# A tenth embedding table by one-hot products instead of gathers, for three of four batch tiles

## What was changed

The table of 1250 rows that comes first in the list is put last among the gathered ones. Tile 0 still gathers it (group of one); for tiles 1 to 3 it is looked up in ten row chunks and three bf16 parts, in products of 384 columns. Its ids and its table (128 x 1280 fp32) are loaded behind the ninth table's and ahead of the tower's weights. VectorE makes ten one-hot blocks and two subtractions ahead of its first fold; TensorE does ten products before the first gram unit, ten before the third and ten before the fourth; ScalarE copies the result once. Tiles 1 to 3 have four groups instead of five, which leaves 65 gathers and moves the later groups' transposes and copies in the program.

```diff
+    PART_TABLE = GATHERED[-1]
+    WIDE = tables[PART_TABLE].shape[0] // RP
+    PART_X = NX
+    FROM = 1
-    ALL = [(t, g) for t in range(TILES) for g in range(NG)]
+    IN_TILE = [NG if t < FROM else NG - 1 for t in range(TILES)]
+    ALL = [(t, g) for t in range(TILES) for g in range(IN_TILE[t])]
+    PB = (TILES - FROM) * TB
...
+            sp.wait_ge(ids_half_ready, IN_THREE.index(PART_X - NSTAGE) + 1)
+            sp.dma_start(ids_row[PART_X % NSTAGE][:, 0:PB],
+                         ids_t_dram[PART_TABLE:PART_TABLE + 1, BATCH - PB:].broadcast_to((RP, PB)),
+                         ).then_inc(ids_row_in[PART_X % NSTAGE], 16)
+            sp.wait_ge(rest_ready, IN_THREE.index(PART_X - NSTAGE) + 1)
+            sp.wait_ge(looked_up, PART_X - NSTAGE + 1)
+            sp.dma_start(table[PART_X % NSTAGE][:], tables[PART_TABLE].rearrange("(p c) d -> p (c d)", c=WIDE),
+                         ).then_inc(table_in[PART_X % NSTAGE], 16)
             sp.dma_start(w1_pairs[:], w1_pairs_dram.rearrange("(c k) n -> k c n", c=CH)).then_inc(tower_in, 16)
...
+            def copy_part():
+
+                act.wait_ge(part_done, 1)
+                nc.scalar.copy(feat_t[:, FROM:, :, :, NGF - 1].rearrange("d t q s -> d t s q"),
+                               across[1][:, 0:PB].rearrange("d (t s q) -> d t s q", s=SG, q=NQ)).then_inc(part_copied, 1)
...
             copy_group(9)
             copy_first(0, 2)
-            copy_group(10)
+            copy_part()
             copy_first(0, 3)
...
+            def columns_part():
+                n = IN_THREE.index(PART_X)
+                dve.wait_ge(wide_ready, 2)
+                dve.wait_ge(ids_half_ready, n + 1)
+                dve.wait_ge(looked_up, IN_THREE[n - 2] + 1)
+                for c in range(WIDE):
+                    nc.vector.tensor_scalar(part_onehot[:, c, :], ids_half[n % 2][:, 0:PB], wide_no[:, c:c + 1], None,
+                                            ALU.is_equal).then_inc(onehot_ready, 1)
+
+            def split_part():
+                n = IN_THREE.index(PART_X)
+                dve.wait_ge(table_in[PART_X % NSTAGE], 16 * (PART_X // NSTAGE + 1))
+                words = table[PART_X % NSTAGE][:]
+                nc.vector.tensor_tensor(rest[n % 2][:], words, top_half(words), ALU.subtract).then_inc(rest_ready, 1)
+                dve.wait_ge(rest_ready, n + 1)
+                nc.vector.tensor_tensor(low[n % 2][:], rest[n % 2][:], top_half(rest[n % 2][:]),
+                                        ALU.subtract).then_inc(low_ready, 1)
+
+            dve.wait_ge(wide_ready, 1)
+            nc.vector.tensor_copy(wide_no[:], wide_int[:]).then_inc(wide_ready, 1)
+            columns_part()
+            split_part()
...
+            def product_part(c, words, start, stop):
+                return nc.tensor.matmul(across[1][:, 0:PB], words[:, c * D:(c + 1) * D], part_onehot[:, c, :],
+                                        start=start, stop=stop)
...
-            pe.wait_ge(group_copied, NG)
+            part_top()
+            pe.wait_ge(group_copied, IN_TILE[0])
             gram_unit(0, 0)
             turn_group(8)
             gram_unit(0, 1)
             turn_group(9)
+            part_rest()
             gram_unit(0, 2)
-            turn_group(10)
+            part_low()
             gram_unit(0, 3)
 
             layer1_bottom(0, range(O1))
-            pe.wait_ge(group_copied, 2 * NG)
+            pe.wait_ge(group_copied, sum(IN_TILE[:2]))
+            pe.wait_ge(part_copied, 1)
             gram_unit(1, 0)
...
             layer2(2, range(O1))
-            turn_group(18)
-            layer1_bottom(3, range(0, OB))
-            turn_group(19)
-            layer1_bottom(3, range(OB, O1))
-
-            pe.wait_ge(group_copied, 4 * NG)
+            turn_group(16)
+            layer1_bottom(3, range(O1))
+
+            pe.wait_ge(group_copied, len(ALL))
             for u in range(UNITS):
                 gram_unit(3, u)
```

More of the change, by code:

```diff
@@ L13, in split_tables @@
     looked_up = fit[:LOOKED_UP]
-    return [i for i in range(len(rows)) if i not in looked_up], looked_up
+    others = [i for i in range(len(rows)) if i not in looked_up]
+    part = min(others, key=lambda i: rows[i])
+    return [i for i in others if i != part] + [part], looked_up
 def dlrm_tower_kernel(nc, split, r_t_dram, ids_dram, ids_t_dram, tables, w1_pairs_dram, w1_bottom_dram, b1_dram, w2_dram,
@@ L63, in dlrm_tower_kernel @@
     NG = len(GROUPS)
-    ALL = [(t, g) for t in range(TILES) for g in range(NG)]
+    IN_TILE = [NG if t < FROM else NG - 1 for t in range(TILES)]
+    ALL = [(t, g) for t in range(TILES) for g in range(IN_TILE[t])]
+    PB = (TILES - FROM) * TB
     EARLY = NX - 1
     IN_TWO = [x for x in range(NX) if x % 3 == 2]
-    IN_THREE = [x for x in range(NX) if x % 3 != 2]
+    IN_THREE = [x for x in range(NX) if x % 3 != 2] + [PART_X]
     WAKE = 6
@@ L99, in dlrm_tower_kernel @@
         h2 = sb("h2", [TB, H2])
-        weighed = sb("weighed", [TB, H2])
         y_col = sb("y_col", [TB, TILES])
@@ L107, in dlrm_tower_kernel @@
         row_no = sb("row_no", [RP, CHUNKS])
+        wide_int = sb("wide_int", [RP, WIDE], i32)
+        wide_no = sb("wide_no", [RP, WIDE])
         first_ids = sb("first_ids", [1, BATCH], i32)
@@ L111, in dlrm_tower_kernel @@
         act_warm = sb("act_warm", [128, 1])
-        zeros = sb("zeros", [128, BANK], fp16)
+        zeros = packed[:].rearrange("b k f -> b (k f)").bitcast(fp16)[:, 0:BANK]
         NSTAGE = 3
-        table = [sb(f"table{i}", [RP, CHUNKS * D]) for i in range(NSTAGE)]
-        rest = [sb(f"rest{i}", [RP, CHUNKS * D]) for i in range(2)]
-        low = [sb(f"low{i}", [RP, CHUNKS * D], bf16) for i in range(2)]
+        table = [sb(f"table{i}", [RP, (WIDE if i == PART_X % NSTAGE else CHUNKS) * D]) for i in range(NSTAGE)]
+        rest = [sb(f"rest{i}", [RP, (WIDE, CHUNKS)[i] * D]) for i in range(2)]
+        low = [sb(f"low{i}", [RP, (WIDE, CHUNKS)[i] * D], bf16) for i in range(2)]
         ids_half = [sb(f"ids_half{i}", [RP, BATCH], fp16) for i in range(2)]
@@ L122, in dlrm_tower_kernel @@
         onehot = [sb(f"onehot{i}", [RP, CHUNKS, BATCH], bf16) for i in range(2)]
+        part_onehot = onehot[0][:].rearrange("p c b -> p (c b)")[:, 0:WIDE * PB].rearrange("p (c b) -> p c b", b=PB)
         turn = [ctx.enter_context(nc.psum_tensor(f"turn{i}", [128, BANK], fp32)) for i in range(2)]
@@ L155, in dlrm_tower_kernel @@
         high_beside = sem("high_beside")
+        wide_ready = sem("wide_ready")
+        part_done = sem("part_done")
+        part_copied = sem("part_copied")
         low_two_ready = sem("low_two_ready")
@@ L200, in load_table @@
                 source = tables[LOOKUPS[x]].rearrange("(p c) d -> p (c d)", c=CHUNKS)
-                sp.dma_start(table[x % NSTAGE][:], source).then_inc(table_in[x % NSTAGE], 16)
+                sp.dma_start(table[x % NSTAGE][:, 0:CHUNKS * D], source).then_inc(table_in[x % NSTAGE], 16)
             def load_ids(x):
@@ L212, in _ @@
             sp.dma_start(table[0][:, 0:PART * D], first[:, 0:PART * D]).then_inc(first_part_in, 16)
-            sp.dma_start(table[0][:, PART * D:], first[:, PART * D:]).then_inc(table_in[0], 16)
+            sp.dma_start(table[0][:, PART * D:CHUNKS * D], first[:, PART * D:]).then_inc(table_in[0], 16)
             for x in range(1, NSTAGE):
@@ L253, in _ @@
                            channel_multiplier=CHUNKS).then_inc(ident_ready, 1)
+            nc.gpsimd.iota(wide_int[:], pattern=[[1, WIDE]], base=0,
+                           channel_multiplier=WIDE).then_inc(wide_ready, 1)
             nc.gpsimd.affine_select(out=second[0:FP], in_=second[0:FP], compare_op=ALU.is_gt, fill=0.0, base=0,
@@ L286, in take_high @@
                     act.wait_ge(looked_up, IN_TWO[n - 1] + 1)
-                nc.scalar.copy(high[:], table[x % NSTAGE][:]).then_inc(high_ready, 1)
+                nc.scalar.copy(high[:], table[x % NSTAGE][:, 0:CHUNKS * D]).then_inc(high_ready, 1)
                 act.wait_ge(high_ready, n + 1)
@@ L324, in relu1, with halve_part @@
                 last.then_inc(h1_act, 1)
+            def halve_part():
+                n = IN_THREE.index(PART_X)
+                act.wait_ge(ids_row_in[PART_X % NSTAGE], 16 * (PART_X // NSTAGE))
+                act.wait_ge(onehot_ready, CHUNKS * (IN_THREE[n - 2] + 1))
+                nc.scalar.copy(ids_half[n % 2][:, 0:PB], ids_row[PART_X % NSTAGE][:, 0:PB]).then_inc(ids_half_ready, 1)
+            def copy_part():
+                act.wait_ge(part_done, 1)
+                nc.scalar.copy(feat_t[:, FROM:, :, :, NGF - 1].rearrange("d t q s -> d t s q"),
+                               across[1][:, 0:PB].rearrange("d (t s q) -> d t s q", s=SG, q=NQ)).then_inc(part_copied, 1)
             def halve_first():
@@ L338, in _ @@
                     prepare(x + 2)
+                if x + 2 == NX:
+                    halve_part()
                 for k in groups_after(x):
@@ L358, in _ @@
             copy_first(1, 2)
```

(79 more changed lines are left out.)

## What the kernel has to compute

```python
e = jnp.stack([tbl_0[ids[:, 0]], ..., tbl_25[ids[:, 25]]], axis=1)       # 512 x 26 x 128, fp32
all_emb = jnp.concatenate([r_bottom_output[:, None, :], e], axis=1)      # 27 features
gram = jnp.einsum('bfd,bgd->bfg', all_emb, all_emb)
z = gram[:, triu_i, triu_j]                                              # 351 pairs of each sample
h = jnp.concatenate([z, r_bottom_output], axis=1)                        # 479
h = jnp.maximum(h @ W_top1 + b_top1, 0.0)                                # 512
h = jnp.maximum(h @ W_top2 + b_top2, 0.0)                                # 256
y = h @ W_top3                                                           # 1
```

## Baseline

| | us |
|---|---|
| median of 3 runs (110.00 to 110.56) | 110.31 |
| profiled execution, its own time | 109.94 |
| span from its first to its last instruction | 108.2 |
| PE busy (share of the span) | 94.8 (88%) |
| GpSimd busy | 69.2 (64%) |
| VectorE busy | 63.3 (58%) |
| ScalarE busy | 44.6 (41%) |
| gathers on the chain that ended last | 61% of the span |
| idle TensorE before the first gram, at 53.23 | 0.67 |
| idle VectorE before its first fold, at 54.71 | 4.40 |
| ScalarE's copy of a group of four, of a group of one | 1.13, 0.39 |
| start of the last tile's gram | 93.54 |

### One profiled run, no edit

One profiled execution on the slowest core, in us unless ns is written; L12 is line 12 of the kernel. 1 busy time (PEld: TensorE's weight loads), 2 busy tenths in 40 slices (PEclk: granted clock), 3 DMA queues, 4 the chain that ended last, 5 costly groups with the idle time before them and its releaser, 6 DMA issues.

```text
span 108.2 us, 3394 instructions
## 1 busy us (share of the span) xinstructions
PE 94.8 (88%) x1468; PEld 64.8 (60%) x1472; DVE 63.3 (58%) x151; ACT 44.6 (41%) x72; POOL 69.2 (64%) x78
## 2 busy tenths in 40 slices
PE   5997999999999999999797499899669897937991
PEld 2133446854547645468576389788658695824870
DVE  3099999999996999995022521842136504017222
ACT  5410374490857433934774107433520450502020
POOL 5778778677777787778777777777777776000000
PEclk9999999999999999999999999999999999999999
DMA  1989783993672799992112222112221111000000
GB/s 21 239 262 375 263 297 109 275 341 99 94 297 73 253 315 258 266 281 63 48 55 61 65 56 58 48 48 62 65 55 48 55 48 56 23 0 6 0 0 1
DMA packets 7344, 13.63 MB, mean 126 GB/s; under 512 B 2531, under 2 KB 3303, under 8 KB 7330
## 3 DMA queue, kind: packets, MB, share of 16 engines
q1 hardware_dynamic: 5154, 8.96, 26.9%
q0 software_dynamic: 2176, 4.46, 14.6%
HBM read 13.41 MB, written 0.00 MB: 124 GB/s over the span
## 4 chain that ended last, share of the span: by engine, by line
POOL 61%; issue 21%; PE 8%; DMA 4%; DVE 3%; POOLq 1%; ACT 0%
POOL raw L265 61%; PE acc L628 2%; DMA raw<-in_tbl,ids_all 2%; PE four_banks L595 2%; DMA ids_all<-in_ids 2%; PE four_banks L645 2%; POOLq L77 1%; DVE pairs L471 1%; DVE packed L474 1%; DVE gram L451 1%; ACT gram L317 0%; PE acc L618 0%; DVE weighed L464 0%; PE four_banks L604 0%; PE turn L585 0%
## 5 line engine op out<-in xcount | busy, mean ns | idle before, releaser
L265 POOL DMA_INDIRECT raw<-in_tbl,ids_all x68 | 67.7, 996 | 21.2 <-issue 20.4
L308 ACT COPY feat_t<-turn 128x512 f32<-128x512 f32 (+1 forms) x20 | 18.3, 936 | 7.9 <-PE turn L585 7.9
L301 ACT COPY feat_t<-acc 128x512 f32<-128x512 f32 x9 | 9.6, 1072 | 21.6 <-PE acc L557 16.3
L413 DVE TENSOR_SCALAR onehot<-ids_half,row_no 128x512 bf16<-128x512 f16 x48 | 15.2, 387 | 4.3 <-ACT ids_half L331 3.4
L595 PE MATMUL four_banks<-feat_t 128*27 128x27 f32 x1024 | 12.8, 192 | 5.6 <-issue 4.7
L451 DVE COPY_PREDICATED gram<-second,four_banks 128x104 f32<-128x104 int32 x16 | 4.5, 283 | 22.3 <-ACT gram L317 19.8
L595 PEld LDWEIGHTS four_banks<-feat_t 128*27 128x27 f32 x1024 | 10.7, 104 | 8.2 <-issue 5.7
L585 PE MATMUL turn<-ident,raw 128*128 128x128 f32 x68 | 11.0, 279 | 2.0 <-DMA raw<-in_tbl,ids_all 1.9
L628 PE MATMUL acc<-pairs_t,w_pairs 126*128 126x128 f32 x96 | 12.4, 277 | 0.0
L557 PE MATMUL acc<-onehot,rest 128*128 128x512 bf16 x47 | 11.1, 379 | 0.7 <-DVE rest L430 0.7
L557 PE MATMUL acc<-onehot,table 128*128 128x512 bf16 x47 | 11.6, 391 | 0.1
(11 more groups left out here) (55 smaller groups left out, 86.4 us busy)
## 6 DMA issues: line engine op xcount, KB each, us to landing
table<-in_tbl SPq DMA_DIRECT2D x8, 512.0 KB, 4.9
ids_row<-in_ids_t SPq DMA_DIRECT2D x8, 256.0 KB, 5.4
raw<-in_tbl,ids_all POOLq DMA_INDIRECT x68, 3.8
w_pairs<-in_w_pairs SPq DMA_DIRECT2D x1, 756.0 KB
table<-in_tbl SPq DMA_DIRECT2D x2, 256.0 KB, 2.7
w<-in_W_top SPq DMA_DIRECT2D x1, 512.0 KB
bottom_t<-in_r_t SPq DMA_DIRECT2D x1, 256.0 KB, 8.5
w_bottom<-in_w_bottom SPq DMA_DIRECT2D x1, 256.0 KB
```

The costliest lines, as they stand in the source:

```text
L265: nc.gpsimd.indirect_dma_start(out=raw[:, t, f - 1, :], out_offset=None, in_=tables[i], in_offset=bass.IndirectOffsetOnAxis(ap=ids_all[:, ...
L301: nc.scalar.copy(feat_t[:, :, :, :, NGF + x].rearrange("d t q s -> d t s q"), acc[x % 2][:].rearrange("d (t s q) -> d t s q", t=TILES, s=S ...
L308: nc.scalar.copy(feat_t[:, t, :, :, fs[0]:fs[-1] + 1].rearrange("d q s f -> d f s q"), turn[k % 2][:, 0:len(fs) * TB].rearrange("d (f s q) ...
L413: nc.vector.tensor_scalar(columns_of[:, c, :], ids[:], row_no[:, c:c + 1], None, ALU.is_equal).then_inc(onehot_ready, 1)
```

## A guess before measuring

TensorE, no longer the gathers, was to bound the last gram. Added work 4.4 - gather waits 1.9 + last copy 0.2 - pauses 1.4 = +1.3 us gave 111.6 us, range 109.0 to 113.4, with 0.62 for slower.

## On the chip

Run time went up by 3.2%.

The changed kernel takes 114.20 us (113.17 to 114.88) against 110.29 us before, a ratio of 1.032 with a 95% interval of 1.025 to 1.040: slower by 3.9 us, outside the predicted range of 109.0 to 113.4. A ratio compares those executions of each kernel that lie within 1.5% of its fastest.

A forecast was written before the change was run, and what follows sets the result against it.

The forecast's parts named there:

- The bound: Before the last gram: gathers alone would allow it near 90.8 instead of 93.54, but TensorE would start it 2.7 us late.
- The products: On TensorE after the ninth lookup: thirty products, 162 ns each, take 4.9 us; with three transposes gone, 4.4 us are added.
- What pays for them: On TensorE: gather waits take up 1.9 us, pauses inside gram units shrink about 1.4; the longer last copy adds 0.2.
- The wait for the weights: Before the first gram: weights queued behind 640 KB land near 53; the 0.67 us wait there is not counted.
- The gathers: On GpSimd: three gathers fewer bring the last one's landing from 92.69 to about 88.94.
- VectorE: Before the first folds: 6 us of one-hots and subtractions in 4.4 us idle delay them, mostly covered by product phases.
- Behind the last gram: After the last gram starts: nothing changes.

The follow-up runs named there:

- before, with the late weights alone: Kernel before with 640 KB that nobody reads loaded after the seventh lookup, ahead of the tower's weights; ratio 1.029, median 114.14 us.
- before, with the late weights, their wait moved: Kernel before with that unread 640 KB load, three engines' wait for the weights moved to first use; 110.37 us at clock 1.00, otherwise 112.08 to 113.14.

## Looking back

### Why the kernel became slower, and where the prediction missed

The main cause is the stretch between the lookups of the nine tables and the first gram unit. The profile of the changed kernel has that unit start at 57.45 us where it started at 53.23, 4.2 us later, and the span grew by 4.4. The 4.2 are three terms: TensorE waits 1.5 us longer for the tower's weights (2.18 us of idle time instead of 0.67), the ten products of the tenth table's upper part come in (1.7 us at full clock), and most of them run at half the clock behind the idle stretch (1.0 us more). From the first gram unit to the last tile's gram the distance hardly changed, except where 27 of the 30 products were left out:

| kernel | first gram | last gram | between |
|---|---|---|---|
| before | 53.23 | 93.54 | 40.31 |
| changed | 57.45 | 97.62 | 40.17 |
| changed, wait for the weights moved to their first use | 55.12 | 95.35 | 40.23 |
| the same with 3 of 30 products | 53.87 | 92.84 | 38.97 |
| changed, wait filled with ten products of zeros | 57.26 | 97.45 | 40.19 |
| changed, wait filled with six | 56.73 | 96.93 | 40.20 |
| before, with the late weights alone | 55.79 | 96.35 | 40.56 |
| before, with the late weights, their wait moved | 53.36 | 93.96 | 40.60 |

Step by step:

- **The bound: right.** The forecast was that the three gathers saved would not show, since TensorE would come to the last group later than the gathers. The chain of waits went from 61% gathers to 83% TensorE, and the last gather started at 88.19 while the transposes that need it ran at 95.88. With 27 of the 30 products left out (and the wait moved) the ratio to the kernel before fell from 1.014 to 0.986, and the intervals (1.008 to 1.021 and 0.969 to 1.003) do not overlap: the products had no room.
- **The products: nearly right in size.** 162 ns each were forecast; ten in a row took 1.72 us at full clock, 172 ns each, which makes 0.3 us over thirty.
- **What pays for them: the sum nearly right, in part by luck.** Between the first gram and the last (without the ten products ahead of the first) the forecast comes to -0.3 us and the traces to -0.14. The twenty products there cost 3.45 us, and the waits for gathers vanished as forecast (1.87 us); the transposes took 0.45 us less and the wait for the last copy 0.24 us more, about as forecast too. The pauses inside gram units with no semaphore behind them fell from 3.12 us (0.73, 1.46 and 0.93) to 1.57 (0.26 and 1.31), 1.55 us less where 1.4 were forecast; but the gram's own products took 0.73 us longer between them, and 0.80 us longer in the run with the moved wait, whose clock stayed at 1.00. So pauses and gram products together gave back 0.8 us and not 1.4. That the sum came out even so is due to terms that the forecast did not have: the tower's products and the transposes of the pairs took 0.70 us less.
- **The wait for the weights: the step that failed first.** The prediction had seen that the weights queue behind a new load of 640 KB, and put their landing near 53, so that it would cost nothing beyond the 0.67 us of idle time that stood there before. The last of the traffic moved between 54.0 and 54.5, and TensorE started at 54.71. The rate was not the miss: 2.4 MB from 42.2 to 53 are 222 GB/s, and 2.48 MB from 43.4 to 54.5 are 223. The start was: the lookup that frees the buffer ended at 42.2, the load was issued at 42.43, and its first bytes moved about a microsecond later. A term of 1.5 us was set to zero, with no room for an error of 0.3 us in the landing. Moving the wait to the weights' first use, nothing else, took the ratio from 1.032 to 1.014, 2.0 us, with intervals that do not overlap; the median of all executions fell by 1.3 us, from 114.20 to 112.89. The three of its ten executions with a granted clock of 1.00 took 111.14 to 112.15 us, about the 111.6 that were forecast for the changed kernel.
- **The granted clock: the step that was missing.** The sum held no term for slow products behind 2.2 us of idle TensorE. The granted clock was at 0.50 from 56 to 58, and the ten products took 2.74 us instead of 1.72. With products of zeros in the wait they took 1.72 again. Of four executions of the changed kernel the one with a granted clock of 1.00 took 113.17 us, 0.2 us inside the predicted range, and the three with 0.985 on average 114.43: it took the late weights and the slow products together to leave the range. Weight loads of the slow products begin at 55.72, 56.04, 56.36 and 56.68, 320 ns apart. The Trainium skill, "TensorE: Matmul & The Clock Gate", section "Wait — 56ns, not 53.3ns?", has back-to-back products of N columns N ÷ 1.2 GHz apart on the gated clock; for 384 columns that gives an estimate of 320 ns, and the trace agrees.
- **The gathers: too hopeful, without effect here.** Three fewer were to bring the last one 3.75 us forward; it came 2.1 us earlier. In the changed kernel one gather, at 52.9, took 2.24 us and the next, at 55.5, 1.22, where others take 0.94. Four of the five profiles of kernels that do the tenth table's work on VectorE show this pair; the fifth, with six products of zeros in the wait, has 1.26 and 1.22 us, and its last gather starts at 87.25. The two kernels with the same extra load and without that work have 0.94 for both. What couples them was not isolated.
- **VectorE: right.** Its 5.5 us of new work cost nothing that the runs show at the grams: with only three products left and all of VectorE's work in place, the first gram started at 53.87, 0.64 us later than before, with one of the ten products still ahead of it.
- **Behind the last gram: nearly right.** Nothing was to change there; the pause inside the last gram grew from 1.59 to 1.92 us, which is the 0.3 us between the last gram's 4.1 us of delay and the span's 4.4.

Left open is why the late weights alone, in the kernel before, cost 2.9%, although 1.87 us of waits for gathers lay behind them. In part the delay was longer: TensorE stood idle for 3.11 us there, and the first gram came 2.56 us later. In the trace the waits for gathers vanish, and a pause longer by 0.86 us and a lower clock in the second layer (1.55 us) take their place; why both came in that kernel the runs do not show. So the sum of separate costs, 1.8 points of ratio for the wait and 2.8 for the products against 1.4 won by all the rest, holds for the order in which the parts were taken away from the changed kernel, and not for putting them into the kernel before.

### What to carry to other kernels

A load put into a queue delays all that stands behind it: look which wait covers the last load of the queue, and whether its first use is really where the wait stands; here moving one wait on three engines was worth 2.0 us by the ratios and 1.3 us by the medians. When work moves from one bound to another that lies within 2 us of it, price the whole engine's path and not the work saved: three gathers saved were worth 1.4% with nearly no products at all (the interval reaches from 3.1% down to a loss of 0.3%), and the products cost 2.8%. And a new idle stretch on TensorE can cost more than its length: here 1.0 us of slow work came on top of 1.5 us.

### What the runs showed of the hardware

- The granted clock fell after TensorE had stood idle for 2.18 us (52.5 to 54.7), at 55 to 56, and was back at 1.00 by 59. It does not follow every such stretch: one of four executions of the changed kernel had 1.00 throughout, and behind 3.11 us of idle time, in the kernel before with the late weights, it stayed at 1.00, and fell at 85 to 88 behind a pause of 1.79 us. In two other runs it fell behind pauses of 1.88 and 1.97 us inside the last gram; in four more, with pauses of 1.92 to 1.99 us there, it did not. The Trainium skill, "TensorE: Matmul & The Clock Gate", section "What's actually happening", says that the clock is gated by how busy the engine has been lately and lists two states, 1.2 and 2.4 GHz; the stretches at 0.50 and 1.00 agree.
- Executions with such a stretch of lower clock are common: on one chip 4 of 8 executions of the kernel before had a granted clock below 1.00, between 0.955 and 0.984, and took 110.21 to 114.48 us, against 110.09 to 110.82 for the other four. Differences of a few per cent between such kernels are not safe without the clock of each execution beside them.
- TensorE pauses inside runs of tiny products where nothing in the profile is waited for: 1.59 us in the last gram before, 1.92 after, 1.98 with the wait filled with ten products of zeros. Inside the gram units from the first to the last tile's they add up to 1.57 to 2.36 us in the four kernels with all thirty longer products, and to 2.67 to 3.60 in the four with three or none. What causes them the runs do not show.
